# Edge scores of a graph attention: from indicator rows over 512 columns to four two-row matmuls in four PSUM banks

## Chip, cores and metric

One Trainium2 chip. The program runs on all 8 of its cores, each with two of the 16 batches, and no core talks to another. The metric is the device time of the slowest core in microseconds (us), the median of several runs.

## What is computed

A graph attention of four iterations runs over each batch, and behind it a selective scan with a gate. In the attention each pair (i, j) of 128 nodes has an edge type 0 to 4 in `adj`, and its score is a sum of a query part of i and a key part of j, both of them by type:

```python
for t in range(T_ITER):                      # 4 iterations
    cmd = _lin(q_base, w_qt[t], b_qt[t])
    xc = x_ctx * var_drop
    pl = _lin(x_loc, w_pl, b_pl)
    pc = _lin(xc, w_pc, b_pc)
    x_joint = jnp.concatenate([x_loc, xc, pl * pc], axis=-1)
    q = _lin(x_joint, w_q, b_q)
    k = _lin(x_joint, w_k, b_k) * _lin(cmd, w_pk, b_pk)[:, None, :]
    v = _lin(x_joint, w_v, b_v) * _lin(cmd, w_pv, b_pv)[:, None, :]
    for i in range(n_types):                 # types 1 to 4 count
        w1, w2 = (wes[i - 1, :d], wes[i - 1, d:])
        s = (q @ w1)[:, :, None] + (k @ w2)[:, None, :]
        edge_score = edge_score + jnp.where(adj == i, s, 0.0)
    e = jnp.where(edge_score > 0, edge_score, ALPHA * edge_score)
    logits = jnp.where(adj_pos, e, jnp.float32(-9000000000000000.0))
    prob = jax.nn.softmax(logits, axis=-1)
    message = jnp.einsum('bij,bjd->bid', prob, v)
    x_ctx = _lin(jnp.concatenate([xc, message], axis=-1), w_mu, b_mu)
```

After it come, per batch: an input projection with a causal convolution of four taps and SiLU, a layer norm, projections, a clipped state recurrence over 128 steps for 256 x 16 states, a gate and an output projection. All of it is float32.

## The kernel before

The two batches of a core (`B` = 2) and the four iterations make eight **slots**, n = 0 to 7; slot n is iteration n // 2 of batch n % 2. Slot n needs the context of slot n - 2, so two chains are interleaved. Each engine runs its instructions in the order in which they are written, and semaphores join the engines. Nothing is scheduled by a tool: the order around the change is the order of the code.

One slot, with the names of the tiles: TensorE multiplies the context `XC` by `wpc` (`third_part`), VectorE makes `PP` from it and from `PL` (`joint`). TensorE then makes the score rows from `XT`, `XC` and `PP` with the folded weights `AREP` (`score_rows`, three matmuls): four query rows (partitions 0 to 3, one per type) and four key rows (partitions 64 to 67, `KROW`). ScalarE adds the bias to the query rows and puts them in `L` (`left_rows`), while VectorE adds a bias to the key rows, spreads each over its own 64 of 256 columns by a multiplication with an indicator (`RI`, loaded by DMA as `ind`), and does so for both halves of the 128 keys (`right_rows`). The other rows of `L` are ones and those of `RI` indicators, so that one matmul of 68 rows by 256 columns gives query + key for four types and 64 keys. Two of them (`scores`) add to a mask that a matmul of the identity with `NM` wrote before: a very large negative number wherever the edge isn't of that type. VectorE then takes the maximum over the four types (`edge_half`, twice, to `ES`), the leaky slope (`EL`), the row maximum (`nmax`), ScalarE the exponential (`EX`), VectorE the inverse sums (`rsum`) and probabilities (`PR`). TensorE turns them (`turn`), ScalarE copies them to `PT`, and `context` multiplies them with the values `U`, which go there by `value_tokens`, `VT` (ScalarE) and `values`. `next_context` (VectorE) makes `XC` of slot n + 2. `kept_context` adds the part of the old context into the same bank.

Small preparations for the scan are spread over the slots ("folds"): in slot 2 a step weight (`step_fold`, matmuls of 16 rows; `WX` and `WXG` on VectorE), in slot 3 the final fold (`last_bias`, `F1`, `F2`), in slots 4 and 5 the layer norm's gain and offset (`WXC`, `PB`).

The first slot waits for weights from DMA and for the folds of the score weights: `gk` and `pkb` matmuls, copied into `AREP` and `row_bias`. After slot 7 come the convolutions (`condition`, `convolve`: banks 2 and 3), gates and the scan, whose units (`TRI`,`E`; `Y`,`BITS`; `HI`) the change does not touch.

PSUM before: banks 0 and 1 scores, 2 and 3 score rows, 4 and 5 values, 6 and 7 contexts. `bank` in a row stands for any of them.

## Time and profile before

| | |
|---|---|
| median of 3 runs | 108.48 us (108.39 to 108.55) |
| profiled execution | 107.99 us |
| its span, slowest core (core 5) | 106.2 us (all cores 102.8 to 106.2) |
| busy: TensorE, VectorE, ScalarE, GpSimd | 94.6, 72.4, 38.2, 39.9 us |
| chain that ended last | PE 69%, DVE 12%, DMA 11% |
| mean granted TensorE clock, core 5 | 0.927 of 2.4 GHz |

The span runs from the first to the last instruction; 1.8 us of the profiled execution lie around it. PE is TensorE's matmuls, PEld its weight loads, DVE VectorE, ACT ScalarE, POOL GpSimd. A float32 matmul stands in the records as two passes, so "x2" is one matmul. Until about 15 us the weights arrive; the slots run from there to about 56 us; the scan takes the rest.

### The profile page before, as it was taken

The page shows a single profiled execution, that of the slowest core. Times are in us where ns is not written, and L with a number is a line of the kernel's source. Part 1 is how long each engine was busy: PE and PEld are TensorE (multiplying, and loading weights), DVE is VectorE, ACT ScalarE, POOL GpSimd, SP SyncE. Part 2 cuts the span into 40 slices and gives each one's busy share as a digit, 9 for nine tenths or more (in the row PEclk, how much of TensorE's full clock was granted, in tenths as well). Part 3 has the DMA queues.
Part 4 walks back from the last instruction along what each step waited for, and adds up shares of the span by engine and source line. Part 5 has one row for each costly group of instructions (what it writes and reads, how often), then busy time and mean ns, then how long its engine had stood idle before and what let it go on. Part 6 is the DMA issues. An engine that isn't in the chain of part 4 may idle for free.

```text
span 106.2 us, 1869 instructions; the slowest of 8 cores (102.8 to 106.2 us)
## 1 busy us (share of the span) xinstructions
PE 94.6 (89%) x659; PEld 69.4 (65%) x659; DVE 72.4 (68%) x229; ACT 38.2 (36%) x107; POOL 39.9 (38%) x54
## 2 busy tenths in 40 slices
PE   6974849999998999999999879997979999999961
PEld 2543539978877899888779557674636667557530
DVE  5130212567889788878677793698999996568781
ACT  5002001224343553453432933352229893242200
POOL 3000030000059000000003279999958976376530
PEclk9996555579999999999999999999999999999996
DMA  2898996000000000000000000000000000000001
GB/s 72 145 138 243 328 266 226 35 0 0 9 0 0 0 3 0 6 0 0 0 0 0 0 0 6 0 0 3 0 0 6 0 3 0 0 6 0 0 0 49
DMA packets 2305, 4.11 MB, mean 39 GB/s; under 512 B 276, under 2 KB 1444, under 8 KB 2296
## 3 DMA queue, kind: packets, MB, share of 16 engines
q1 hardware_dynamic: 1728, 3.41, 11.3%
q10 hardware_dynamic: 568, 0.58, 3.4%
q8 instruction: 5, 0.08, 0.3%
q14 instruction: 4, 0.03, 0.1%
HBM read 3.86 MB, written 0.13 MB: 38 GB/s over the span
## 4 chain that ended last, share of the span: by engine, by line
PE 69%; DVE 12%; DMA 11%; issue 3%; SPq 2%; POOL 1%; DVEq 0%
PE bank L278 67%; DMA W<-w 11%; DVE V L903 3%; SPq L260 2%; DVE rest L623 1%; DVE p L839 1%; DVE ES L694 1%; POOL E L248 1%; PE bank L410 1%; DVE WXG L620 1%; DVE CT L617 1%; DVE inv L826 1%; DVE HI L253 1%; PE bank L545 0%; SPq L264 0%
## 5 line engine op out<-in xcount | busy, mean ns | idle before, releaser
L903 DVE TENSOR_TENSOR_SCAN V<-bank,HI 128x128 f32<-128x128 f32 x64 | 22.3, 400 | 7.0 <-PE bank L278 7.0
L253 POOL TENSOR_TENSOR HI<-V,CR 128x512 f32<-128x512 f32 x15 | 20.2, 1356 | 7.8 <-DVE V L903 7.8
L278 PE MATMUL bank<-TRI,E 128*128 128x128 f32 x128 | 18.5, 288 | 0.7 <-POOL E L248 0.6
L278 PEld LDWEIGHTS bank<-TRI,E 128*128 128x128 f32 x128 | 15.6, 191 | 4.1 <-issue 2.8
L968 ACT ACTIVATE HI<-bank 128x512 f32<-128x512 f32 x16 | 9.6, 598 | 19.5 <-PE bank L278 19.3
L278 PE MATMUL bank<-Y,BITS 48*128 48x512 bf16 x32 | 9.8, 382 | 0.1
L278 PE MATMUL bank<-RI,L 68*128 68x256 f32 x32 | 9.6, 426 | 0.0
L278 PE MATMUL bank<-XC,W 128*128 128x128 f32 x44 | 9.6, 301 | 0.0
L694 DVE TENSOR_REDUCE ES<-bank 128x64 f32<-128x256 f32 x16 | 6.8, 425 | 3.8 <-PE bank L278 3.6
L1134 POOL TENSOR_SCALAR root_of<-mv 128x1 f32<-128x1 f32 x2 | 0.5, 225 | 22.5 <-DVE mv L784 22.4
L278 PE MATMUL bank<-idle 128*128 128x512 bf16 x21 | 7.8, 515 | 1.0 <-DVE idle L625 1.0
L278 PE MATMUL bank<-HI,W 128*32 128x128 f32 x128 | 6.6, 284 | 1.5 <-POOL HI L253 1.4
L278 PEld LDWEIGHTS bank<-XC,W 128*128 128x128 f32 x44 | 7.1, 203 | 1.2 <-DVE XC L623 0.8
L248 POOL TENSOR_TENSOR E<-XN,BT 128x512 f32<-128x512 f32 (+1 forms) x7 | 7.2, 1061 | 1.5 <-DVE BT L617 1.5
L623 DVE SCALAR_TENSOR_TENSOR RI<-bank,row_bias,RI 4x256 f32<-4x256 f32 x16 | 7.0, 477 | 0.8 <-PE bank L278 0.3
L278 PE MATMUL bank<-XT,W 128*128 128x128 f32 (+1 forms) x22 | 5.3, 327 | 1.7 <-DMA W<-w 1.7
L278 PEld LDWEIGHTS bank<-RI,L 68*128 68x128 f32 x32 | 6.0, 207 | 1.1 <-issue 0.5
L278 PEld LDWEIGHTS bank<-HI,W 128*32 128x32 f32 x128 | 2.6, 108 | 5.9 <-POOL HI L253 2.8
L1108 POOL COPY RI<-RI 68x512 f32<-68x512 f32 x2 | 1.2, 608 | 13.2 <-DMA RI<-ind 13.2
L1110 POOL TENSOR_SCALAR nA<-nA 128x16 f32<-128x16 f32 x1 | 0.3, 284 | 14.2 <-ACT nA L968 14.2
L968 ACT ACTIVATE E<-XN,BT 128x160 f32<-128x160 f32 x16 | 5.5, 416 | 0.0
L968 ACT ACTIVATE L<-bank,row_bias 4x128 f32<-4x128 f32 x8 | 2.9, 358 | 6.9 <-PE bank L278 6.9
(156 smaller groups left out, 172.3 us busy)
## 6 DMA issues: line engine op xcount, KB each, us to landing
ROWS<-rows SPq DMA_DIRECT2D x1, 912.0 KB, 10.8
W<-w SPq DMA_DIRECT2D x2, 256.0 KB, 6.6
W<-w SPq DMA_DIRECT2D x1, 512.0 KB, 11.6
W<-w SPq DMA_DIRECT2D x1, 384.0 KB, 9.5
W<-w SPq DMA_DIRECT2D x1, 320.0 KB, 10.6
W<-w SPq DMA_DIRECT2D x1, 192.0 KB, 11.6
W<-w SPq DMA_DIRECT2D x1, 160.0 KB, 7.7
RI<-ind ACTq DMA_DIRECT2D x1, 136.0 KB
```

Of the source, the lines that this page charges most:

```text
L248: return e.tensor_tensor(E[:, u, first * P:(first + groups) * P].rearrange("p (g n c) -> p g n c", n=NST, c=CG), x4, b4, ALU.mult)
L253: return e.tensor_tensor(HI[:, u, :].rearrange("p (g t) -> p g t", g=GU), V[:, u % NV, :].rearrange("p (g t) -> p g t", g=GU), CR[:, u // ...
L260: sp.dma_start(W[:, a:b], w128[:, a:b]).then_inc(s[f"w{i}_loaded"], 16)
L278: return nc.tensor.matmul(o, a, b, start=start, stop=stop, **k)
L410: nc.tensor.transpose(bank[U_BANK[n % B]][:, TP], PR[:, n, :], ident).then_inc(s["p_turned"], 1)
L617: return nc.vector.tensor_tensor(o, a, b, op)
L620: return nc.vector.tensor_scalar(o, a, s1, s2, op0) if op1 is None else nc.vector.tensor_scalar(o, a, s1, s2, op0, op1)
L623: return nc.vector.scalar_tensor_tensor(out=o, in0=a, scalar=sc, in1=b, op0=op0, op1=op1)
L694: nc.vector.tensor_reduce(ES[:, n, half * HALF:(half + 1) * HALF], bank[S_BANK[half]][:, S_COLS[n % B]].rearrange("p (k j) -> p j k", k=TY ...
L903: x = nc.vector.tensor_tensor_scan(V[:, u % NV, gs], bank[u % NBANKS][:, gs], HI[:, u, gs], 0.0, ALU.max, ALU.min)
L968: return nc.scalar.activation(o, i, f, bias=bias, scale=scale, **k)
L1108: nc.gpsimd.tensor_copy(RI[:, b, :], RI[:, B, :]).then_inc(s["ind_copied"], 1)
```

## The change

Each edge type now gets its own pair of rows and its own PSUM bank. The score rows come out at partitions 32k (query of type k + 1) and 32k + 1 (its key), for k = 0 to 3: 98 weight columns of `AREP` instead of 68. `L` holds query and ones, `R` ones and key, both of 98 partitions and 128 columns: a scale and a bias per partition (`left_scale`, `left_bias`, `right_scale`, `right_bias`) turn the unwanted row into ones. `RI`, its DMA and its copies are gone. Both read the same bank now, and `R` waits for `L`. `scores` is four matmuls of two rows by 128 columns, each at a row offset of 32k and into bank k. One reduction of VectorE (`edges`) reads all four banks.

The score rows move into the context banks (6 and 7), the convolutions into the value banks (4 and 5). `row_bias` becomes a product with weights of 128 columns (`edge_w`), accumulated from query and key bias.

Some orders change with it. On TensorE all three score-row matmuls stand together, the kept context moves behind the masks of the next slot, the folds behind the scores, and `condition` behind `context`. On VectorE the fold copies move from before the reduction to behind `next_context`. The memset of `AREP` goes to GpSimd.

```diff
             def score_rows(n, c):
-                return mm(bank[R_BANK[n % B]][0:LROWS, 0:S], AREP[:, c, n, :], parts(n)[c], c == 0, c == 2)
+                return mm(bank[C_BANK[n % B]][0:RROWS, ROW], AREP[:, c, n, 0:RROWS], parts(n)[c], c == 0, c == 2)
...
             def scores(n):
                 b = n % B
-                if n in folds:
-                    folds[n](1)
                 pe.wait_ge(s["l_ready"], n + 1)
-                for half in range(2):
-                    pe.wait_ge(s["r_ready"], 2 * n + half + 1)
-                    mm(bank[S_BANK[half]][:, S_COLS[b]], L[:, b, :], r_half(R, b, half), False, True).then_inc(s["s_product"], 1)
+                pe.wait_ge(s["r_ready"], n + 1)
+                for k in range(TYPES):
+                    own = slice(QUAD * k, QUAD * k + 2)
+                    x = mm(bank[k][:, S_COLS[b]], L[own, b, :], R[own, b, :], False, True)
+                x.then_inc(s["s_product"], 1)
...
-                for half in range(2):
-                    mm(bank[S_BANK[half]][:, S_COLS[b]], ident_bf, NM[:, b, half].rearrange("p k j -> p (k j)"), True, False)
+                for k in range(TYPES):
+                    mm(bank[k][:, S_COLS[b]], ident_bf, NM[:, b, k, :], True, False)
...
+            pe.wait_ge(s["edge_w_ready"], 2)
+            mm(bank[6][:, 109:109 + SLOTS], edge_w[:, 0, :], w("bq").broadcast_to((P, SLOTS)), True, False)
+            mm(bank[6][:, 109:109 + SLOTS], edge_w[:, 1, :], pkb[:], False, True).then_inc(s["key_fold_product"], 1)
...
+            ts(left_bias[:], bank[6][:, 109:109 + SLOTS], left_scale[:, 0:1], right_scale[:, 0:1], ALU.mult, ALU.add).then_inc(s["row_bias_ready"], 1)
+            ts(right_bias[:], bank[6][:, 109:109 + SLOTS], right_scale[:, 0:1], left_scale[:, 0:1], ALU.mult, ALU.add).then_inc(s["row_bias_ready"], 1)
...
             def right_rows(n):
...
                 v.wait_ge(s["rows_product"], n + 1)
+                v.wait_ge(s["l_ready"], n + 1)
...
-                for half in range(2):
-                    stt(r_half(R, b, half)[KROW:LROWS].rearrange("p (k j) -> p k j", k=TYPES),
...
+                ts(R[0:RROWS, n % B, :], bank[C_BANK[n % B]][0:RROWS, ROW], right_scale[0:RROWS, 0:1], right_bias[0:RROWS, n:n + 1],
+                   ALU.mult, ALU.add).then_inc(s["r_ready"], 1)
+
+            def edges(n):
+
+                v.wait_ge(s["s_product"], n + 1)
+                nc.vector.tensor_reduce(ES[:, n, :], scored[:, :, S_COLS[n % B]].rearrange("p k j -> p j k"), AX.X, ALU.max
...
             def left_rows(n):
                 act.wait_ge(s["rows_product"], n + 1)
-                a_(L[0:TYPES, n % B, :], bank[R_BANK[n % B]][0:TYPES, 0:S], ACT.Identity, bias=row_bias[0:TYPES, n:n + 1]).then_inc(s["l_ready"], 1)
+                a_(L[0:RROWS, n % B, :], bank[C_BANK[n % B]][0:RROWS, ROW], ACT.Identity, bias=left_bias[0:RROWS, n:n + 1],
+                   scale=left_scale[0:RROWS, 0:1]).then_inc(s["l_ready"], 1)
```

TensorE before, from the scores of slot 4 to the row product of slot 5 (`RI,L` are the scores, `NM,BITS` the masks, `XC,W` the third part and then the kept context, `WX,W` half of a fold):

```order
L278 MATMUL bank<-RI,L 128x256 x2
L278 MATMUL bank<-PT,U 128x128
L278 MATMUL bank<-W,VT 128x128
L278 MATMUL bank<-XT,AREP 68x128
L278 MATMUL bank<-NM,BITS 128x256 x2
L278 MATMUL bank<-XC,W 128x128
L278 MATMUL bank<-XC,AREP 68x128
L278 MATMUL bank<-XC,W 128x128
L278 MATMUL bank<-WX,W 128x48
L278 MATMUL bank<-PP,AREP 68x128
```

And now, the same stretch (`R,L` are the scores; of the two `XC,W` the first is the third part in this slot):

```order
L288 MATMUL scored<-R,L 128x128 x4
L288 MATMUL bank<-WX,W 128x48 x2
L288 MATMUL bank<-PT,U 128x128
L288 MATMUL bank<-W,VT 128x128
L288 MATMUL scored<-NM,BITS 128x128 x4
L288 MATMUL bank<-XC,W 128x128 x2
L288 MATMUL bank<-XT,AREP 98x128
L288 MATMUL bank<-XC,AREP 98x128
L288 MATMUL bank<-PP,AREP 98x128
```

The fold stands behind the scores and ahead of the context (`PT,U`), and nothing but row matmuls is left between the third part and the last row product.

VectorE before, in slot 4, from the key rows to the row maximum:

```order
L623 SCALAR_TENSOR_TENSOR RI<-bank,row_bias,RI 4x256 x2
L623 SCALAR_TENSOR_TENSOR WXC<-bank,WXG 128x48 x2
L694 TENSOR_REDUCE ES<-bank 128x64 x2
L623 SCALAR_TENSOR_TENSOR XC<-bank,W,MB 128x128
L623 SCALAR_TENSOR_TENSOR EL<-ES 128x128
L704 TENSOR_REDUCE nmax<-EL 128x1
```

And now:

```order
L638 TENSOR_SCALAR R<-bank,right_scale,right_bias 98x128
L714 TENSOR_REDUCE ES<-scored 128x128
L641 SCALAR_TENSOR_TENSOR XC<-bank,W,MB 128x128
L641 SCALAR_TENSOR_TENSOR WXC<-bank,WXG 128x48 x2
L641 SCALAR_TENSOR_TENSOR EL<-ES 128x128
L723 TENSOR_REDUCE nmax<-EL 128x1
```

The two `WXC` operations have moved from ahead of the reduction to between it and the leaky slope. The same holds for the copies of slots 2, 3 and 5.

## Rows read from the trace of the kernel before

**Rows 1.** The page's slices: tenths busy, clock in tenths, GB/s moved.

```profile
PE   6974849999998999999999879997979999999961
...
PEclk9996555579999999999999999999999999999996
...
GB/s 72 145 138 243 328 266 226 35 0 0 9 0 0 0 3 0 6 0 0 0 0 0 0 0 6 0 0 3 0 0 6 0 3 0 0 6 0 0 0 49
```

**Rows 2.** Timeline of VectorE, slots 5 to 6: start, length (us), engine, operation, idle before.

```profile
43.82 0.85 DVE L694 TENSOR_REDUCE ES<-bank 128x64 f32<-128x256 f32 x2 [0.22 <-PE bank L278]
44.71 0.35 DVE L623 SCALAR_TENSOR_TENSOR XC<-bank,W,MB 128x128 f32<-128x128 f32 x1
44.98 0.28 DVE L623 SCALAR_TENSOR_TENSOR EL<-ES 128x128 f32<-128x128 f32 x1
45.29 0.29 DVE L704 TENSOR_REDUCE nmax<-EL 128x1 f32<-128x128 f32 x1
45.64 0.35 DVE L623 SCALAR_TENSOR_TENSOR PP<-bank,W,PL 128x128 f32<-128x128 f32 x1
...
46.66 0.88 DVE L623 SCALAR_TENSOR_TENSOR RI<-bank,row_bias,RI 4x256 f32<-4x256 f32 x2
47.99 0.86 DVE L694 TENSOR_REDUCE ES<-bank 128x64 f32<-128x256 f32 x2 [0.46 <-PE bank L278]
```

**Rows 3.** Timeline of ScalarE in the same slot.

```profile
45.61 0.40 ACT L968 ACTIVATE EX<-EL,nmax 128x128 f32<-128x128 f32 x1 [0.64 <-DVE nmax L704]
...
46.52 0.36 ACT L968 ACTIVATE L<-bank,row_bias 4x128 f32<-4x128 f32 x1 [0.41 <-PE bank L278]
47.19 0.46 ACT L968 ACTIVATE VT<-bank,pvb,pv 128x128 f32<-128x128 f32 x1 [0.31 <-PE bank L278]
```

**Rows 4.** Timeline of TensorE in the same slot.

```profile
45.12 0.49 PE L278 MATMUL bank<-XC,W 128*128 128x128 f32 x2
...
46.05 0.44 PE L278 MATMUL bank<-PP,AREP 128*68 128x128 f32 x2
...
47.29 1.10 PE L278 MATMUL bank<-RI,L 68*128 68x256 f32 x4
```

**Rows 5.** Timeline of TensorE in the scan: four matmuls in column strips, then the next.

```profile
86.10 0.43 PE L278 MATMUL bank<-HI,W 128*32 128x128 f32 x8
86.46 1.16 PE L278 MATMUL bank<-TRI,E 128*128 128x128 f32 x8
```

**Rows 6.** Timeline of TensorE: matmuls of 48 columns, then the next.

```profile
57.36 0.58 PE L278 MATMUL bank<-WXC,XST 128*128 128x48 f32 x4
57.78 1.96 PE L278 MATMUL bank<-WIN,X 128*128 128x256 f32 x8
```

**Rows 7.** Timeline of VectorE: folds of slots 2 and 4.

```profile
32.24 0.97 DVE L620 TENSOR_SCALAR WXG<-WX,W 128x48 f32<-128x48 f32 x2
...
39.35 0.32 DVE L623 SCALAR_TENSOR_TENSOR WXC<-bank,WXG 128x48 f32<-128x48 f32 x2
```

**Rows 8.** Timeline of VectorE: reductions of slots 0 (second half), 1 and 2.

```profile
22.53 0.42 DVE L694 TENSOR_REDUCE ES<-bank 128x64 f32<-128x256 f32 x1 [0.43 <-PE bank L278]
...
26.02 0.85 DVE L694 TENSOR_REDUCE ES<-bank 128x64 f32<-128x256 f32 x2 [0.46 <-PE bank L278]
...
30.70 0.85 DVE L694 TENSOR_REDUCE ES<-bank 128x64 f32<-128x256 f32 x2 [0.40 <-PE bank L278]
```

**Rows 9.** Timeline of TensorE in slot 2: a fold of 16 rows, then the row product.

```profile
28.17 0.39 PE L278 MATMUL bank<-W 16*128 16x16 f32 x2
28.49 0.44 PE L278 MATMUL bank<-PP,AREP 128*68 128x128 f32 x2
```

**Rows 10.** Timeline of TensorE at the start: key folds, bias product, scores of slot 0.

```profile
15.80 1.32 PE L278 MATMUL bank<-gk,W 128*128 128x32 f32 x6
17.06 0.20 PE L278 MATMUL bank<-pkb,W 128*4 128x8 f32 x2
...
20.58 1.91 PE L278 MATMUL bank<-RI,L 68*128 68x256 f32 x4
```

More of the change, by code:

```diff
@@ L81, in sb @@
             return ctx.enter_context(nc.sbuf_tensor(name, shape, dt))
-        bank = [ctx.enter_context(nc.psum_tensor(f"bank{i}", [P, 512], F32)) for i in range(8)]
+        scored = ctx.enter_context(nc.psum_tensor("scored", [P, TYPES, 512], F32))
+        bank = [scored[:, i, :] for i in range(TYPES)] + [ctx.enter_context(nc.psum_tensor(f"bank{i}", [P, 512], F32))[:] for i in range(TYPES, 8)]
         W = sb("W", [P, WIDE])
@@ L214, in build_program, with conv, columns @@
         block = ctx.enter_context(nc.Block())
-        S_BANK, R_BANK, U_BANK, C_BANK = (0, 1), (2, 3), (4, 5), (6, 7)
-        S_COLS = [slice(b * TYPES * HALF, (b + 1) * TYPES * HALF) for b in range(B)]
+        U_BANK, C_BANK = (4, 5), (6, 7)
+        S_COLS = [slice(b * S, (b + 1) * S) for b in range(B)]
+        ROW = slice(3 * S, 4 * S)
         PC, TP, VP = slice(P, 2 * P), slice(2 * P, 3 * P), slice(3 * P, 4 * P)
-        CONV_BANK, PROJ_BANK = R_BANK, C_BANK
-        R = RI[:, 0:B]
-        def r_half(t, b, half):
-            return t[:, b, half * TYPES * HALF:(half + 1) * TYPES * HALF]
+        PROJ_BANK = C_BANK
+        def conv(b):
+            return bank[U_BANK[b]][:, 2 * S:2 * S + DI]
+        def columns(t, r):
+            return t.rearrange("p n (k r) -> p n k r", r=QUAD)[:, :, :, r]
         def e_engine(u):
@@ L433, in context, with prepare @@
                 mm(bank[C_BANK[n % B]][:, 0:S], U[:, n, :], PT[:, n, :], False, True).then_inc(s["context_product"], 1)
-            front_early(0)
+            def prepare(n):
+                masked(n + 1)
+                if n not in folds:
+                    kept_context(n)
+                third_part(n + 1)
+                if n in folds:
+                    kept_context(n)
+            masked(0)
             third_part(0)
-            pe.wait_ge(s["row_bias_ready"], 2)
             for n in range(SLOTS - 1):
@@ L444, in _ @@
                 scores(n)
+                if n in folds:
+                    for c in range(OC):
+                        folds[n](c)
                 if n > 0:
@@ L577, in _ @@
             context(SLOTS - B)
+            condition(0)
             scores(SLOTS - 1)
@@ L762, in _ @@
                 right_rows(n)
+                if n == SLOTS - 1:
+                    next_context(n - 1)
+                edges(n)
+                if 0 < n < SLOTS - 1:
+                    next_context(n - 1)
                 if n in folds:
                     folds[n]()
-                if n == SLOTS - 1:
-                    next_context(n - 1)
-                for half in range(2):
-                    edge_half(n, half)
-                if 0 < n < SLOTS - 1:
-                    next_context(n - 1)
                 leaky(n)
@@ L1034, in _ @@
             act.wait_ge(s["conv_product"], 1)
-            a_(TH[:], bank[CONV_BANK[0]][:, 0:DI], ACT.Tanh, scale=0.5).then_inc(s["conv_tanh"], 1)
+            a_(TH[:], conv(0), ACT.Tanh, scale=0.5).then_inc(s["conv_tanh"], 1)
             keep_values(SLOTS - 1)
```

120 lines of the change are left out of this document (56 added, 64 removed).

## The prediction

> **What bounds the kernel now.** I read the page's slices first [rows 1]: through the attention slots the TensorE row is near 9 and looks like the bound. That row misleads, because a waiting matmul's neighbours overlap it in the records. So I read one plain slot (no fold in it) engine by engine. On VectorE [rows 2] slot 5's reduction starts at 43.82 and slot 6's at 47.99: a period of 4.17. In between: reduction 0.89 to XC, XC 0.27, EL 0.31, nmax 0.32 to EX on ScalarE [rows 3], 1.05 through exp, inverse sum and PR to the key rows RI at 46.66, 0.63 from there to the score matmul at 47.29 [rows 4], 0.70 from it to the next reduction. These add up to 4.17 and hold no slack. TensorE waits for PP (46.05) and for RI (47.29). So the slot is **one chain of latencies**, and what counts is the length of that chain. A second chain runs beside it: XC, matmul XC,W at 45.12, PP at 45.64, PP,AREP at 46.05, L at 46.52. It has room now, because RI starts at 46.66 whether or not L is finished.
>
> **A plain slot afterwards.** Time 0 is the start of the reduction.
> Reduction: one of 512 elements instead of two of 256. A reduction of 128 elements takes 0.29 and one of 256 takes 0.43 [rows 2], so 0.14 per 128 and 0.70 for 512. Bounds: 0.70 and, should each bank cost its own start, the two old ones, 0.85. I take 0.70; the same elements are read in the same way.
> Then XC at 0.73, ready for TensorE at 1.14. Four masks (0.21 together, as many columns as the old two), the kept context (0.22) and the third part come in turn from 0.76: third part at 1.19, PP at about 1.64.
> From PP on the path is now serial, and this is what the change adds. PP 0.35 and 0.06 to the matmul; 0.47 to L [rows 3, 4] and 0.02 more for 98 weight columns instead of 68; L with a scale beside the bias takes 0.46, the duration of VT, which has both, against 0.36 for the old L [rows 3] (bounds 0.36 and 0.46; I take the upper, the form is VT's). R waits for L, because both read the same bank: 0.04, and 0.32 for a 128-column operation between nmax's 0.29 and PP's 0.35 [rows 2]. That leaves 0.12 to the score matmuls.
> **Score matmuls**: four of 128 columns, two rows each, in four row strips. Nothing in the trace runs four row strips. The nearest row is HI,W: four matmuls in four column strips, eight passes, and the next group starts 0.36 later (86.10 to 86.46) [rows 5], where eight passes one after another would take 8 times 0.11. If row strips overlap like that, the reduction follows as after one stalled matmul, 0.52 (45.12 to 45.64) [rows 2, 4], plus 0.03. If they don't, weight loads set the pace: passes of 48 columns come 0.105 apart (four from 57.36 to 57.78) [rows 6], so six more passes add 0.6. I take 0.55, the lower end; HI,W is the only row with strips at all.
> The Trainium skill, TensorE: Matmul & The Clock Gate, section Measured speedup vs the span model, says that matmuls in different row groups run at once and gives 3.07 times for four of 32 rows. No run here shows it yet; it speaks for 0.55.
> PP to reduction: 0.41 + 0.49 + 0.46 + 0.04 + 0.32 + 0.12 + 0.55 = 2.39, rounded up to 2.41 for the waits between. The plain slot is 1.64 + 2.41 = **4.05 against 4.17**. The shorter reduction, the eviction of key rows (0.88 to 0.32) and the earlier scores save over 0.8 in work, but most of it is eaten by the L, R sequence, which was parallel.
>
> **Where folds moved.** On VectorE the fold copies stood between RI and the reduction, where it waited 0.46 anyway [rows 2]. Now they stand between XC and EL. EL and PP move back by their length; PP has only some 0.05 of room (nmax would end at 1.59, the third part is there at 1.64).
> Slot 2: two copies, 0.4, then WXG (0.97 for two [rows 7]) behind nmax, so PP at 2.7: 5.1. Slot 3: the final fold (0.5 of TensorE) now precedes context, XC slips to 0.81, a small add 0.17: 4.25. Slot 4: two WXC, 0.32 together [rows 7], less the 0.05: 4.35. Sum 13.7. Before, the three slots took 43.82 - 30.70 = 13.12 [rows 2, 8]. **+0.6.** Slot 5: one copy of 0.2: 4.2, no change.
> On TensorE the opposite: the slot with the 16-row fold was 30.70 - 26.02 = 4.68 [rows 8], since each fold matmul between the rows cost 0.32 (28.17 to 28.49) [rows 9]. In the new place it lies beside the reduction: 4.05, **-0.6**. Of these 0.32 two weight passes explain 0.21, and 0.1 is left.
> The Trainium skill, TensorEngine Tiling (Array Packing), section Key Properties, says that changing the tiling mode drains the array. The trace agrees as far as those 0.1 go. By this rule the new scores change the mode twice in each slot, 14 times; both changes fall in waits (scores wait for R, context for PT), so the sum stays; were they on the path, it would be 0.1 to 0.2 per slot, 1 us in all.
>
> **Start.** The bias product now uses weights of 128 columns in two f32 matmuls: four passes of 0.21, from six in 1.26 (15.80 to 17.06) [rows 10], less 0.13 for the one of four columns: +0.7. The 136 KB of indicator rows are no longer loaded; at the page's 226 to 328 GB/s in those slices [rows 1] this is up to 0.5 earlier for the weights that TensorE waits for, or nothing if the other queue was not in their way; I take 0.35. The memset of AREP goes to GpSimd, which idles there, and the small memsets take its place on VectorE, long before the first product. The two bias operations replace one copy; rows wait for them, and the masks and third part (0.43 each at 1.2 GHz) cover that. Slot 0 then starts 0.35 later, but its scores, 20.58 to the end of the last reduction at 22.95 (2.37) [rows 8, 10], shrink to about 0.85 + 0.70: -0.8. Behind it the chain to slot 1 is 0.94 + 2.41 = 3.35 against 3.07: +0.3. **Net -0.15.**
>
> **End.** From slot 6 on TensorE is the path. It saves 0.5 on the last scores (1.10 busy [rows 4] to 0.36 and the wait); the convolution shares a bank with the values now, its bias matmul moves in front of the scores and of the gate, and two mode changes cost 0.2. **-0.2.** The scan stage is unchanged.
>
> **Sum:** -0.15 - 0.6 + 0.6 + 0 - 0.2 = -0.35. The profiled execution took 107.99 for a span of 106.2; the median is 108.48, and I carry the difference over to it: **108.1**. A comparison can tell about 0.2% here, 0.22 us, so this lies just outside that edge.
>
> **Rivals.**
> Row strips run one after another (weight loads serial). Place: between R and the reduction, in each of the seven slots after the start. It decides from the point where the group takes over 0.6. Price 0.6 x 7 = 4.2: 112.3. Against: HI,W overlaps; for: its weights have 32 columns each, these 128. Chance 0.13.
> The serial pieces are longer than taken: a four-bank reduction at 0.85, R at 0.35 or later, mode changes in the path. 0.1 to 0.2 per slot, about +1.0: 109.1. This is the side "slower", and decides from 0.04 per slot on. Chance 0.16.
> TensorE's clock. The slowest core ran at 1.2 GHz until about 22 us and at 2.4 GHz from then on [rows 1]; it had been busy since the weights came. Afterwards it has holes there (waits for the bias, short scores), so the rise may come later. A plain f32 matmul costs 0.2 more at 1.2 GHz, a slot has about ten on TensorE, of which half are covered: +1.0: 109.1. Later in the kernel I expect no fall, as waits stay below 1 us. Chance 0.12.
> The serial pieces are shorter: L at 0.36, R at 0.29, the whole 0.5 of the load. 0.13 x 7 + 0.15, -1.1: 107.0. The likelier if the slots before were bound by TensorE after all. Chance 0.16.
> The forecast with its own range, 107.5 to 108.7: chance 0.43.
>
> **How the numbers follow.** Range 106.9 to 109.9: the forecast, the shorter and longer pieces and the clock; only serial strips (0.13) and a tail are left out. Of the forecast's 0.43, 0.27 is faster by over 0.2%, 0.12 within it, 0.04 slower; the shorter case is faster, the other three slower, of which 0.02 may end faster and 0.03 the same. Together: faster 0.45, same 0.15, slower 0.40.
>
> **What would show it.** The period of slots 5 and 6 on VectorE: 4.2 and 4.05; 4.7 if strips are serial. The four R,L matmuls starting within 0.05 of each other in each pass. The reduction at 0.70. R starting behind L and not behind PR. EL 0.4 behind XC in slots 2 and 4. The first slot's rows later by 0.3 to 0.7. The rise of the clock on each core. The forecast is wrong where L and R turn out not to be on the path, or where the slots are bound by TensorE's order.

## The result and the profile after

The changed kernel takes **111.75 us** (111.35 to 113.25) against 108.44 us (107.98 to 108.55) of the kernel before on the same chip: ratio **1.029** [1.023, 1.034], slower. The forecast was 108.1 with a range to 109.9. The profiled execution took 111.52, its span is 109.7 (core 6; all cores 102.5 to 109.7) against 106.2. All ratios below are to the kernel before, run beside the one in question. They count fast executions alone: left out is one in which a die's cores run over 1% longer at a lower clock, or that takes over 1.5% more than its kernel's fastest, which a late rise of the clock can do too; medians are of all executions (and e5_real_filler has no ratio).

The span grew by 3.5 us. From the reductions on VectorE the slowest cores give: start up to the reduction of slot 1, +1.53; the six periods from there to the reduction of slot 7, +1.55; behind it +0.45. From slot 1 on the slot periods (start of a reduction to start of the next) agree within 0.02 us on all eight cores of each of the two kernels, so they are a sharper measure than the total:

| slot | 1 | 2 | 3 | 4 | 5 | 6 | sum | behind slot 7's reduction |
|---|---|---|---|---|---|---|---|---|
| before | 4.68 | 4.88 | 4.20 | 4.05 | 4.17 | 4.94 | 26.92 | 53.26 |
| forecast | 4.05 | 5.1 | 4.25 | 4.35 | 4.2 | 4.05 | | |
| after | 4.27 | 5.53 | 4.88 | 4.44 | 4.37 | 4.97 | 28.46 | 53.71 |

The page's slices of after, beside [rows 1]: TensorE's clock rises one slice later, and TensorE has more slices below 9.

```profile
PE   6962789999986898898999987999788999999961
...
PEclk9996555557999999999999999999999999999996
```

**The plain slot.** VectorE, then ScalarE, then TensorE in slot 1 of core 6 (start, length, engine, operation, idle before). They answer to [rows 2], [rows 3] and [rows 4].

```profile
27.55 0.69 DVE L714 TENSOR_REDUCE ES<-scored 128x128 f32<-128x512 f32 x1 [0.71 <-PE scored L288]
...
29.23 0.35 DVE L641 SCALAR_TENSOR_TENSOR PP<-bank,W,PL 128x128 f32<-128x128 f32 x1 [0.21 <-PE bank L288]
...
29.78 0.29 DVE L638 TENSOR_SCALAR PR<-EX,rsum 128x128 f32<-128x128 f32 x1
30.70 0.41 DVE L638 TENSOR_SCALAR R<-bank,right_scale,right_bias 98x128 f32<-98x128 f32 x1 [0.64 <-ACT L L986]
31.82 0.69 DVE L714 TENSOR_REDUCE ES<-scored 128x128 f32<-128x512 f32 x1 [0.71 <-PE scored L288]
```

```profile
30.14 0.46 ACT L986 ACTIVATE L<-bank,left_bias,left_scale 98x128 f32<-98x128 f32 x1 [0.59 <-PE bank L288]
```

```profile
29.64 0.46 PE L288 MATMUL bank<-PP,AREP 128*98 128x128 f32 x2
...
31.26 0.50 PE L288 MATMUL scored<-R,L 2*128 2x128 f32 x8 [0.38 <-DVE R L638]
31.56 0.51 PE L288 MATMUL bank<-W 16*128 16x16 f32 x4
```

PP starts 1.68 into the slot; then PP to its matmul 0.41, to L 0.50, L to R 0.56, R to scores 0.56, scores to reduction 0.56: 4.27. VectorE is idle 0.64 in front of R, and the one who ends that wait is L, not TensorE. That is the serial pair, L and then R.

**Slot 2**, VectorE, GpSimd and TensorE:

```profile
32.80 0.24 DVE L747 COPY WX<-W 128x64 f32<-128x64 f32 x1
32.96 0.18 DVE L749 COPY WX<-bank 128x32 f32<-128x32 f32 x1
33.06 0.67 DVE L641 SCALAR_TENSOR_TENSOR EL<-ES 128x128 f32<-128x128 f32 x1
...
33.97 0.89 DVE L638 TENSOR_SCALAR WXG<-WX,W 128x48 f32<-128x48 f32 x2
34.78 0.34 DVE L641 SCALAR_TENSOR_TENSOR PP<-bank,W,PL 128x128 f32<-128x128 f32 x1
```

```profile
31.71 1.26 POOL L1129 TENSOR_TENSOR TE<-SMALL 5x512 f32<-5x512 f32 x1
32.93 2.48 POOL L1133 TENSOR_TENSOR WIN<-W,ROWS 128x256 f32<-128x256 f32 x4
```

```profile
35.17 0.46 PE L288 MATMUL bank<-PP,AREP 128*98 128x128 f32 x2 [1.05 <-DVE PP L641]
```

EL takes 0.67 here and 0.28 in every slot where GpSimd is idle. GpSimd runs TE and WIN all through the piece in which VectorE now has six operations between XC and PP (two WX, EL, nmax, two WXG); before, the two WX stood in front of the reduction. TensorE waits for that PP too, and for longer than anywhere else in the slots: 1.05 us.

**Slot 3**, TensorE, VectorE and ScalarE:

```profile
38.83 1.03 PE L288 MATMUL bank<-XC,W 128*128 128x128 f32 x4
39.70 0.38 PE L288 MATMUL bank<-XT,AREP 128*98 128x128 f32 x2
```

```profile
38.42 0.35 DVE L641 SCALAR_TENSOR_TENSOR XC<-bank,W,MB 128x128 f32<-128x128 f32 x1 [0.38 <-PE bank L288]
...
39.35 0.35 DVE L641 SCALAR_TENSOR_TENSOR PP<-bank,W,PL 128x128 f32<-128x128 f32 x1
```

```profile
38.87 0.45 ACT L986 ACTIVATE F<-bank 128x128 f32<-128x128 f32 x2
```

XC waits 0.38 for a context that stands behind the final fold. And the kept context of a folded slot stands ahead of the next rows and waits for F (ready at 39.32; it starts at 39.37 in the merged row above). So the row products start at 39.70, and PP, which started at 39.35, is multiplied at 40.13: 0.78 later, where the plain slot has 0.41.

### The profile page after: what moved, and what is told of

The parts are those of the page before. It is cut to its first block, busy times and chain, and to the rows that moved or that the text cites. A ratio compares the mean times of both kernels' runs of the same rounds, so it can differ in the third digit from the quotient of the medians.

```text
span 109.7 us, 1968 instructions; the slowest of 8 cores (102.5 to 109.7 us)
## 1 busy us (share of the span) xinstructions
PE 94.9 (87%) x707; PEld 69.5 (63%) x707; DVE 66.3 (60%) x226; ACT 38.8 (35%) x107; POOL 41.0 (37%) x54
## 4 chain that ended last, share of the span: by engine, by line
PE 61%; DVE 16%; DMA 10%; issue 4%; ACT 3%; SPq 2%; POOL 1%; DVEq 0%
PE bank L288 32%; PE scored L288 27%; DMA W<-w 10%; DVE V L921 3%; ACT L L986 3%; DVE ES L714 3%; DVE R L638 2%; SPq L270 2%; DVE rest L641 1%; DVE p L857 1%; POOL E L258 1%; DVE CT L635 1%; DVE WXG L638 1%; DVE inv L844 1%; DVE HI L263 1%
## 5 line engine op out<-in xcount | busy, mean ns | idle before, releaser
L921 DVE TENSOR_TENSOR_SCAN V<-scored,HI 128x128 f32<-128x128 f32 x64 | 22.3, 400 | 7.0 <-PE scored L288 7.0
L288 PE MATMUL scored<-TRI,E 128*128 128x128 f32 x128 | 18.5, 288 | 0.7 <-POOL E L258 0.6
L288 PEld LDWEIGHTS scored<-TRI,E 128*128 128x128 f32 x128 | 15.6, 191 | 4.1 <-issue 2.7
L986 ACT ACTIVATE HI<-scored 128x512 f32<-128x512 f32 x16 | 9.6, 597 | 19.5 <-PE scored L288 19.3
L288 PE MATMUL scored<-Y,BITS 48*128 48x512 bf16 x32 | 9.8, 382 | 0.1
L714 DVE TENSOR_REDUCE ES<-scored 128x128 f32<-128x512 f32 x8 | 5.5, 692 | 5.8 <-PE scored L288 5.8
L288 PE MATMUL scored<-idle 128*128 128x512 bf16 x21 | 7.9, 521 | 1.0 <-DVE idle L643 1.0
L986 ACT ACTIVATE L<-bank,left_bias,left_scale 98x128 f32<-98x128 f32 x8 | 3.7, 458 | 9.5 <-PE bank L288 9.5
L638 DVE TENSOR_SCALAR R<-bank,right_scale,right_bias 98x128 f32<-98x128 f32 x8 | 3.3, 410 | 5.7 <-ACT L L986 4.6
L288 PE MATMUL scored<-R,L 2*128 2x128 f32 x64 | 4.7, 338 | 2.1 <-DVE R L638 2.1
```

The costliest lines, as they stand in the source:

```text
L288: return nc.tensor.matmul(o, a, b, start=start, stop=stop, **k)
L638: return nc.vector.tensor_scalar(o, a, s1, s2, op0) if op1 is None else nc.vector.tensor_scalar(o, a, s1, s2, op0, op1)
L714: nc.vector.tensor_reduce(ES[:, n, :], scored[:, :, S_COLS[n % B]].rearrange("p k j -> p j k"), AX.X, ALU.max).then_inc(s["es_ready"], 1)
L921: x = nc.vector.tensor_tensor_scan(V[:, u % NV, gs], bank[u % NBANKS][:, gs], HI[:, u, gs], 0.0, ALU.max, ALU.min)
L986: return nc.scalar.activation(o, i, f, bias=bias, scale=scale, **k)
```

## The experiments

### Is the order L, then R the price?

**e1_r_free**: R is made from XT in SBUF, so that it need not wait for L. The scores lack the key part.

```diff
                 v.wait_ge(s["rows_product"], n + 1)
-                v.wait_ge(s["l_ready"], n + 1)
-                ts(R[...], bank[C_BANK[n % B]][0:RROWS, ROW], right_scale...
+                ts(R[...], XT[0:RROWS, n % B, :], right_scale...
```

> The changed kernel, but R is made from XT in SBUF, so that it waits neither for L nor for its bank; the scores then lack the key part. Theory (the L, R sequence is what the slots lost): R starts with L or before, the plain slot falls from 4.27 to about 3.75, slots 1 to 6 together from 28.46 to about 25.5, the time from 111.75 to about 108.5. Rival (the slots are bound by TensorE's order or by the fold copies, R merely starts late): slots stay above 27.5, time above 110.8. The clock's rise is untouched by both.

Measured 109.18 us (107.47 to 110.22) beside 108.28 of the kernel before, ratio 0.999 [0.993, 1.006]. Slots 3.83, 5.53, 4.43, 3.99, 3.92, 4.97: four of them shorter by 0.44 or 0.45, slots 2 and 6 by nothing, so that the sum is 26.67 where 25.5 was expected. The order costs 0.44 per slot where the slot hangs on it. R takes 0.35 here instead of 0.41, but it ends 0.11 before L (core 0), so its other source does not make the slot shorter. Taking away the wait alone was not tried: L and R would then read the same partitions of one bank at once.

**e6_before_r_waits**: the same wait put into the kernel before.

```diff
                 v.wait_ge(s["rows_product"], n + 1)
+                v.wait_ge(s["l_ready"], n + 1)
```

> The kernel before with one wait more: the eviction of the key rows (RI) also waits for that of the query rows (L), as the change makes R wait for L. Nothing else is changed. Theory (the order L, then R is what the change adds to the chain from PP to the scores): in slot 5 of before RI started at 46.66 behind PR and L ended at 46.88, so RI starts 0.25 to 0.3 later and each of the seven slots is longer by that: the slots from ES1 to ES7 sum to 26.9 + 1.6 = 28.5 (plain slot 4.45), the tail +0.2, time 110.2 (109.6 to 110.6). Rival (the slots are bound by TensorE's own order, and the evictions have room): the slots stay at 26.9, time 108.4.

Measured 112.22 us (111.75 to 114.12), ratio **1.031** [1.024, 1.038]: this one wait costs the kernel before as much as the whole change. Slots 5.99, 4.92, 4.63, 4.38, 4.49, 4.94, in sum 29.35 where 28.5 was expected. Slots 3 to 5 grow by 0.43, 0.33 and 0.32, about as expected, slots 2 and 6 hardly at all (0.03 and 0.00); slot 1 grows by 1.31, over half of the whole, which was not expected. The rows show why (VectorE, then GpSimd, core 3):

```profile
31.14 0.88 DVE L623 SCALAR_TENSOR_TENSOR RI<-bank,row_bias,RI 4x256 f32<-4x256 f32 x2 [1.01 <-ACT L L969]
32.05 1.13 DVE L729 COPY WX<-W 128x64 f32<-128x64 f32 x1
...
33.32 0.75 DVE L695 TENSOR_REDUCE ES<-bank 128x64 f32<-128x256 f32 x2
```

```profile
31.85 1.25 POOL L1113 TENSOR_TENSOR TE<-SMALL 5x512 f32<-5x512 f32 x1
```

The copy that took 0.20 before now starts 0.20 after TE and takes 1.13: it ends 0.08 after TE does, and with it the reduction is late.

### Do the row strips overlap?

**e7_one_strip**: all four score matmuls read the rows of type 1 (the scores leave out the rows of the other types).

```diff
-                    own = slice(QUAD * k, QUAD * k + 2)
+                    own = slice(0, 2)
```

> The changed kernel, but all four score matmuls read the two rows of type 1 (one row strip, partitions 0 and 1); each still writes its own bank. The scores of types 2 to 4 are therefore left wrong, the work is the same in shape and number. Theory (the four strips overlap in the changed kernel, and the strips are what gives it): the eight passes follow one another, R,L takes 0.8 to 1.0 instead of 0.50, R to reduction 0.4 to 0.6 longer, slots sum to 28.5 + 6 x 0.5 = 31.5, time 111.7 + 3.5 = 115 (114 to 116.5). Rival (the overlap comes from the different banks, or from two-row weights being loaded fast whatever the strip): unchanged, 111.7, R,L still 0.50. A side effect to watch: TensorE's records are fuller in slot 0, and the rise of the granted clock may move.

Measured 119.58 us (117.23 to 121.97), ratio 1.086 [1.074, 1.099]. TensorE of core 1:

```profile
30.07 1.12 PE L288 MATMUL scored<-R,L 2*128 2x128 f32 x8 [0.38 <-DVE R L638]
31.04 0.51 PE L288 MATMUL bank<-W 16*128 16x16 f32 x4
```

In slot 1 the scores take 0.97 to the next matmul in place of 0.30 (31.26 to 31.56 in after); in slot 5, where the next matmul has 128 rows, they take 1.05 in place of 0.44. Slots 1, 5 and 6 are longer by 0.60 to 0.62: the rival's price of 0.6 was right, its condition was not met. The Trainium skill, TensorE: Matmul & The Clock Gate, section Measured speedup vs the span model, gives 3.07 times for four groups of 32 rows; for two rows each the traces show 0.97 / 0.30 = 3.2 and 1.05 / 0.44 = 2.4, so they agree in kind. Seven slots at 0.6 make 4.2 of the 7.8 us; the rest lies mostly in stretches at half clock, see below.

### The folds

**e4_folds_wait**: VectorE's fold copies stand behind R, where it waits 0.71 for the scores; TensorE's folds behind the values; the kept context ahead of the context in folded slots, so that the next rows don't wait for it.

```diff
+                if n - 1 in folds:
+                    folds[n - 1]()
                 edges(n)
                 if 0 < n < SLOTS - 1:
                     next_context(n - 1)
-                if n in folds:
-                    folds[n]()
```

> The changed kernel with the fold copies of VectorE moved from behind XC into the wait between R and the reduction of the next slot, and the fold matmuls of TensorE from ahead of the context product to behind the values. Theory (the new places of the folds cost 1.2 us over slots 2 to 5: they hold up XC and EL): slots 2 to 5, 19.22 now, come near 4 x 4.27 = 17.1, time about 109.7. Rival (L and R are later than anything the folds hold up, so they are covered): no gain except WXG's 0.9 in slot 2, time 111.

Measured 109.26 us (107.48 to 110.81) beside 108.28 of the kernel before, ratio 1.001 [0.996, 1.007]. Slots 4.27, 4.36, 4.52, 4.31, 4.31, 4.98 = 26.75: 1.71 less than after, and 0.17 less than before. So the new places of the folds cost more than the 1.54 that the slots had lost. The order of L and R is a second price of about the same size (e1: 1.79); the two together are more than the loss, since the shorter reduction (0.69 for 0.85) and the shorter scores give time back.

### What holds slot 2?

**e15_pool_later**: GpSimd's TE moves to the start, each of its four WIN products behind an R of slots 3 to 6. **e18_r_free_pool** is e1 with the same, **e17_before_pool** the kernel before with it.

```diff
                 for k in range(TAPS):
+                    pool.wait_ge(s["r_ready"], k + 4)
                     tt(WIN4[:, k, :], ...
```

> The changed kernel with GpSimd's side work moved out of slot 2: TE at the start, each of the four WIN products behind an R of slots 3 to 6, where VectorE waits for the scores anyway. Complete. Theory (in slot 2 GpSimd and VectorE block each other: EL took 0.67 there against 0.28, WXG 0.89 against 0.39 where nothing ran on GpSimd, and since the change these stand in front of PP): EL 0.28, WXG 0.4 to 0.5, slot 2 (5.53) shorter by 0.7 to 0.9, the other slots as before, sum 27.6 to 27.8, time 0.8 less than the changed kernel: 110.8. Rival (those durations are VectorE's own, read from queueing): slot 2 stays at 5.53.

> The version in which R is made from XT and does not wait for L (its scores lack the key part), with GpSimd's side work moved in the same way. In the version without the move, slots 1, 3, 4, 5 were each 0.44 shorter and slot 2 not at all (5.53). Theory (in slot 2 the copy WX waited for GpSimd's TE, 0.59 against 0.20, and ate the 0.44): slot 2 now 5.53 - 0.44 - 0.8 = 4.3, slots 24.6 to 25.5. Rival (something in TensorE's order holds slot 2): slot 2 no shorter than in the run before this one.

> The kernel before with GpSimd's side work moved in the same way. Complete. Theory: WXG there takes 0.97 in front of PP in slot 2 ([rows 7]); without GpSimd beside it 0.4, so slot 2 (4.88) is 0.4 to 0.5 shorter and the time 108.0, faster than the kernel before by 0.4%. Rival (the row product had room in that slot): no difference.

e15: 110.43 us (110.40 to 110.71), ratio 1.017 [1.012, 1.022]; slot 2 is 4.58 in place of 5.53, the others are unchanged. e18: 108.48 us beside 108.75, ratio 0.987 [0.981, 0.993]; slot 2 is 4.23, so of the two parts together (0.95 + 0.44 = 1.39) 1.30 comes once GpSimd is out of the way. e17: slot 2 is 4.39 in place of 4.88, its time 108.43 us, ratio 0.999 [0.995, 1.003]: half a microsecond less in the slots of all cores, and no more than noise in the total. Slot 2 of e15, VectorE, core 2:

```profile
32.86 0.28 DVE L641 SCALAR_TENSOR_TENSOR EL<-ES 128x128 f32<-128x128 f32 x1
...
33.38 0.39 DVE L638 TENSOR_SCALAR WXG<-WX,W 128x48 f32<-128x48 f32 x2
```

EL 0.28 for 0.67, WXG 0.39 for 0.89. Also the 0.97 of [rows 7], on which the forecast of this slot was built, was a blocked WXG: in e17 it takes 0.39.

### The start

**e3_bias_early**: the query part of the bias product moves to the folds of the query weights, where TensorE waits for DMA.

```diff
+            mm(bank[5][:, 16:16 + SLOTS], edge_w[:, 0, :], w("bq").broadcast_to((P, SLOTS)))...
...
-            mm(bank[6][:, 109:109 + SLOTS], edge_w[:, 0, :], w("bq").broadcast_to((P, SLOTS)), True, False)
```

> The changed kernel, but the query bias product stands with the query folds, where TensorE waits for weights, and only the key one stays behind the key folds. Theory (both products lie on the path of every core's start): 0.43 us less on every core, time 111.3. Rival (it lies beside a wait for weights or only shifts the clock's rise against the work): no change beyond noise.

Measured 110.64 us, ratio 1.023 [1.015, 1.032]. From the first product with XT to the first mask 2.55 us, 2.98 in after and 2.38 in before: a gain of 0.43.

The slowest core also hides a gain at the start. The first product with XT starts at 11.81 on the mean of the eight cores (13.73 in before), but at 14.62 on the last one (14.82 on before's slowest). The mean is 11.8 to 13.0 in after and all its variants and 13.7 to 14.6 in before and its three; that the load of the indicators is no longer there would explain it, but no run shows it alone. So on the mean core the reduction of slot 1 comes 0.65 earlier than in before, and the mean span grew by only 1.3 us (104.5 to 105.8), while on the slowest core it comes 1.53 later.

Much of the rest of the start hangs on TensorE's clock. It stands at 1.2 GHz on every core early in slot 0 and rises to 2.4 GHz in slot 0 or 1. In the kernel before it rose at most 5.5 us after the first mask on all eight cores. In after it rose 2.9 to 4.0 us behind it on five cores and 8.1 to 9.2 us on three, core 6 among them; between first mask and reduction of slot 1 lie 8.6 us where it rises early and 9.95 where late. Four runs ask why.

**e2_warm_slot0** puts an idle bf16 matmul of 512 columns in front of the scores of slot 0 and one behind its values, **e5_real_filler** f32 matmuls of real data in the same places. **e14_dense_slot0** lets the scores of slot 0 read 98 rows each instead of two (they then hold all types at once). **e13_before_hole** makes RI wait for L in slot 0 of the kernel before.

```diff
+                if n == 0:
+                    stay_warm(1, 5)            # e5: mm(bank[5][:, 0:P], w("wpl"), XT[:, 0, :])
                 scores(n)
...
-                    own = slice(QUAD * k, QUAD * k + 2)
+                    own = slice(0, RROWS) if n == 0 else slice(QUAD * k, QUAD * k + 2)
```

> The changed kernel with two idle matmuls of 512 columns more, in the holes of slot 0 (ahead of the scores and behind the values). Theory (the slowest core is slow because its clock rises late, and it rises late because TensorE does little in slot 0): fewer cores rise after 22 us, the slowest core gains about 1 us, the median core nothing or loses 0.1 to 0.3; time near 110.8. Rival (the rise has nothing to do with slot 0, the slowest core is chance or DMA): spread of the cores as before, time 111.7 to 112.2.

> The changed kernel with two more f32 matmuls of 128 columns on real data (the weights wpl and XT, result unused) in slot 0: one ahead of the score matmuls, one between values and masks, where TensorE waits. The run before this one, with bf16 matmuls of zeros in the same places, left the late rise of the clock as it was (110.56, rise up to 9.3 us after the first mask). Theory (what TensorE multiplies there makes the difference: zeros did not count, f32 data does): no core rises later than 6 us after the first mask, as in the kernel before, time 110.6 or less. Rival (a few hundred ns of filler do not alter it, whatever the data): again three or more cores rise 8 to 9.5 us after the first mask, time 111 to 112. Slots from ES1 to ES7 28.46 in both cases.

> The changed kernel, but in slot 0 alone each of the four score matmuls reads all 98 rows of L and R instead of two (the scores of the first slot are therefore left wrong); they can't overlap then and TensorE works for about as long as in the kernel before (1.9 us at 1.2 GHz). Theory (TensorE's clock rises late in the changed kernel because the two-row scores of slot 0 leave its array nearly idle just there): no core rises later than 5.6 us after the first mask, as in the kernel before; NM to ES1 9.3 to 9.7 on every core (8.6 early plus some 1.0 for the longer scores), time 111.0 to 112. Rival (the wait for L and R in front of the scores is the cause, and two rows are as good as 98): some cores still rise 8 to 9.5 us after the first mask, with NM to ES1 near 10.9. The slots from ES1 to ES7 stay at 28.46 in both.

> The kernel before, with RI waiting for L in slot 0 alone: a short hole in TensorE's work ahead of the first dense scores. Theory (the thin scores, not the hole, make the clock rise late): all cores rise within 5.6 us of the first mask, ES1 0 to 0.3 later than in the kernel before, slots 26.9, time 108.3 to 108.7. Rival (the hole is enough): in some cores the clock rises 8 us or more after the first mask, as it did in one core of the run in which RI waits in every slot, and ES1 is 1 to 1.5 later there; time 108.5 to 110, by whether the core that is slowest anyway is hit.

| run | scores of slot 0 | TensorE in front of them | cores with a rise over 6.5 us after the first mask |
|---|---|---|---|
| before, e17 | dense | nearly no wait | 0 and 0 of 8 |
| e13, e6 | dense | waits for L, RI | 4 and 1 of 8 |
| e14 | dense, 98 rows | waits for L, R | 0 of 8 (latest 6.2) |
| after, e3, e4, e15 | two rows | waits for L, R | 3, 2, 4 and 6 of 8 |
| e11, e12, e16 | two rows | waits for L, R | 3, 4 and 4 of 8 |
| e1, e18, e8 | two rows | R does not wait for L | 3, 6 and 1 of 8 |
| e7 | two rows, one strip | waits for L, R | 3 of 8 |
| e2, e5 | two rows | wait filled | 5 and 4 of 8 |

My theory that the thin scores (two rows) alone do it fell with e13: late rises come with dense scores (68 rows) too, once a wait of TensorE stands in front of them. In e13 the two cases stand side by side, core 3 (late) and core 5 (early):

```profile
21.12 0.63 PE L278 MATMUL bank<-PP,W 128*128 128x128 f32 x2
21.67 2.04 PE L278 MATMUL bank<-RI,L 68*128 68x256 f32 x4
```

```profile
20.76 1.10 PE L278 MATMUL bank<-RI,L 68*128 68x256 f32 x4 [0.42 <-DVE RI L623]
```

On core 5 the clock had risen before and the wait is 0.42. On core 3, still at 1.2 GHz, it is only 0.12: the scores start 0.55 behind the matmul in front of them, 0.43 in before. The median of e13 was 109.73 us beside 108.39, but the interval of the ratio (1.001 [0.996, 1.006]) holds no change; whether it shows in the total depends on which core is hit. Nor is the wait alone the cause: filled in e2 (110.56 us, ratio 1.021 [1.010, 1.033]) and e5 (lowest time 110.61) the rise was as late. e14 (111.91 us, ratio 1.025 [1.017, 1.032]) had no core over 6.2. So thin scores and the wait each go with late rises, and what decides on a single core stays open.

The clock could also fall back later. In e7, where two-row passes take about 1 us of each slot, it fell on every core once or twice behind slot 1 and rose again at 35 to 65 us; on six cores the fall came 2.3 to 3.2 us behind a wait of 1.02 us in slot 2, and on core 6 once more at 61.77, behind 3.7 us of which the records show TensorE busy for 3.67. One core of e14 fell too, at 33.37, behind the wait of slot 2, which is 1.05 us as in after and ends at 31.30 (core 3: busy us by engine, then the granted clock):

```profile
30.00:34.00 4.00, 2.56 (x23) 2.02 (x22) 2.53 (x8) 1.58 (x5) 1.68 (x5) 0.92 0.00 0
```

The prediction had expected no fall, as waits would stay below 1 us. In after itself, where TensorE waits 1.05 in slot 2 as well, no core fell.

### Repaired versions

**e8_all**, **e12_repairs**, **e16_repairs_pool** and **e11_key_bank** combine e3 and e4 with a convolution that no longer waits for the last value bank; e8 and e11 also write the key rows a second time in the other context bank, so that R need not wait for L.

```diff
+                if n in APART:
+                    key_rows(n, c)
...
+            condition(1)            # bank 3, ahead of the last turn
             turn(SLOTS - 1)
             turn_convolved(0)
             context(SLOTS - 1)
-            condition(1)
```

> A repaired version of the changed kernel, complete: fold copies of VectorE in the wait ahead of the reduction of the next slot, kept context ahead of the context, the query bias product moved to the query folds, the key rows a second time in the other context bank (slots 0 to 3, 5 and 6), so that R need not wait for L, and the convolution of batch 1 in bank 3 ahead of the last turn. Theory (each of these was on the path, and they add up): slots as without L's wait and with folds covered, 3.85 to 4.1 each, sum 24.3 to 25.3 against 28.46; the first mask 0.4 earlier; tail 53.3; time 106.8 (106.0 to 107.8), faster than both kernels. Rival (three more matmuls of key rows per slot put TensorE on the path: 3 x 0.22 = 0.66 in place of the 0.44 won): slots sum 26.5 to 27, time 108.5 to 109.5. Second rival (the late clock rise decides): slots as in the theory, but start 1.2 to 2 later than in the kernel before, time 108.

> The changed kernel with the fold copies of VectorE in the wait ahead of the next reduction, the kept context ahead of the context, the query bias product at the query folds, and the convolution of batch 1 in bank 3 ahead of the last turn. R still waits for L. Complete. From the runs so far: slots 26.75 (as with the folds moved alone), first mask 0.43 earlier, tail 53.37, so 1.7 + 0.4 + 0.35 = 2.5 off the changed kernel: 109.2 where the slowest core's clock rises late, 108.0 where it rises early; median 108.7 (107.8 to 109.5). Rival (one of the moves is paid for elsewhere, for instance the convolution ahead of the last turn): 110 to 111.

> As the run before it, with the key rows of slots 2, 5 and 6 a second time in the other context bank, so that R there doesn't wait for L; the part of them that needs only XT is issued ahead of the masks, since in the version with key rows for six slots TensorE was late with the last row product (PP was ready at 46.09, PP,AREP came at 46.41). Complete. Theory (TensorE's order was what ate the gain there): slots 3.96, 4.36, 4.52, 4.06, 4.13, 4.97 = 26.0, time 0.75 less than the run before it: 108.0 (107.1 to 108.8). Rival (the second products cost what the wait gives): slots 26.6 to 26.9, no difference to the run before it.

> The repaired version (folds in the wait, kept context ahead of context, bias product early, convolution ahead of the last turn; R waits for L) with GpSimd's side work moved. Complete. Theory: EL and PR of slot 2 take 0.28 in place of 0.44 and 0.68, sum of slots 26.84 - 0.3 to 0.5 = 26.4, time 0.4 less than without the move: 108.0 (107.3 to 108.8), 0.3 to 0.5% faster than the kernel before. Rival (other waits cover them): 108.4, no difference.

| run | us | ratio | slots | behind slot 7 |
|---|---|---|---|---|
| e8_all | 109.28 | 1.002 [0.996, 1.007] | 4.18, 4.72, 4.59, 4.28, 4.35, 4.97 | 53.37 |
| e12_repairs | 108.36 | 0.997 [0.993, 1.001] | 4.14, 4.58, 4.52, 4.31, 4.32, 4.97 | 53.38 |
| e11_key_bank | 108.50 | 0.998 [0.993, 1.003] | 3.93, 4.76, 4.52, 4.35, 4.43, 4.97 | 53.36 |
| e16_repairs_pool | 110.05 | 1.015 [1.007, 1.024] | 4.14, 4.58, 4.52, 4.31, 4.32, 4.97 | 53.38 |

The medians of the kernel before beside them were 108.57 (e8), 108.39 (e12, e11) and 108.75 (e16). e12 undoes the loss and no more. e8 was expected at a sum of 24.3 to 25.3 and has 27.09, e11 at 26.0 and has 26.96, against 26.84 in e12: the second key rows gain nothing. In e11 they shorten slot 1 to 3.93 as expected, but not slots 4 and 5, and slot 2 is longer (4.76 for 4.58): there TensorE is late. In e11, slot 5 (the rows being made are those of slot 6), core 0:

```profile
39.86 0.42 PE L290 MATMUL bank<-XT,AREP 128*98 128x128 f32 x2
40.12 0.39 PE L290 MATMUL scored<-NM,BITS 128*128 128x128 bf16 x4
40.34 0.44 PE L290 MATMUL bank<-XC,W 128*128 128x128 f32 x2
```

```profile
40.82 0.35 DVE L652 SCALAR_TENSOR_TENSOR PP<-bank,W,PL 128x128 f32<-128x128 f32 x1 [0.50 <-PE bank L290]
```

XC was finished at 39.80, its matmul starts at 40.34, and PP comes 2.06 into the slot, where e12 has it at 1.73 and the forecast had 1.64. From PP on the slot takes 2.37 in e11 and 2.59 in e12. So the freed R gives 0.22 here, half of what it gave in e1, and the later PP takes 0.33. In e8 it takes 2.55 in the slots with second products: nearly nothing is won. e16 has e12's slots to 0.02, where 0.4 less was expected, and is yet slower by its ratio; its profiled execution (108.63) does not show where, so this stays open.

## Why the prediction was wrong

The forecast took 0.35 off the span, and it grew by 3.5. The misses are 1.68 at the start, 0.19 in slot 1, 1.12 in slots 2 to 4 (where the folds moved), 0.20 in slot 5 and 0.68 from slot 6 on, in sum 3.9.

**The bound (right for the plain slots).** The plain slot is one chain of latencies through both engines: in slots 1, 3, 4 and 5 e1 took 0.44 out by one link alone, and e6 put 0.32 to 0.43 into slots 3 to 5 of the kernel before. That TensorE's high busy share misleads held, too, though e11 shows that its order comes next once R is free.

**The plain slot, 4.05 (wrong: 4.27).** The structure was right, the sizes of three links were not: R 0.41, not 0.32; L to R with 0.10 between them, not 0.04; and 0.15 from R to the scores, not 0.12. The first half, up to PP, was 0.04 longer. Taken right were the reduction (0.69 for 0.70), L (0.46 for 0.46) and the scores (0.56 for 0.55, strips overlapping). R's bounds were two operations of 128 columns with other operands; the kind that it has, two scalars per partition and a source in PSUM, was not in the trace. So the 0.22 turned a gain of 0.12 into a loss of 0.10.

**The folds, +0.6 (wrong: +1.72 in slots 2, 3, 4).** Within the slots this is the step that failed most, and it failed on every core. Slot 2: 5.53 for 5.1, 0.26 of it in front of PP. I had counted the two copies and EL at their free lengths and WXG at 0.97, without asking what GpSimd does at that moment. EL took 0.67 for 0.28; and the 0.97, too, was a length beside GpSimd (0.39 without it), so the forecast held half of the collision unseen. e15 prices the whole at 0.95 of the slot. Slot 3: 4.88 for 4.25; seen was the final fold ahead of the context (XC idle 0.38), overlooked that the kept context, now in front of the row products, waits for F, which costs 0.29 (from PP to the reduction 2.88, in the plain slot 2.59). Slot 4: 4.44 for 4.35, slot 5: 4.37 for 4.2: in both, the fold of TensorE ahead of the context held XC back by 0.15, which I had priced in slot 3 alone. These rows show it in slot 5 (TensorE, then VectorE).

```profile
46.11 0.50 PE L288 MATMUL scored<-R,L 2*128 2x128 f32 x8 [0.38 <-DVE R L638]
46.55 0.64 PE L288 MATMUL bank<-WX,W 128*128 128x48 f32 x4
47.03 0.45 PE L288 MATMUL bank<-PT,U 128*128 128x128 f32 x2
```

```profile
47.52 0.35 DVE L641 SCALAR_TENSOR_TENSOR XC<-bank,W,MB 128x128 f32<-128x128 f32 x1 [0.15 <-PE bank L288]
```

**Slot 1, -0.6 (-0.41)**: right in kind; the rest is the plain slot's error. **Slot 6** I named with 4.05 among the signs. It was 4.94 before and is 4.97, and no run that freed R or moved a fold changed it: it is no plain slot, as the part on the end itself had said.

**The start, -0.15 (wrong: +1.53 on the slowest core).** On the slowest core this is the largest miss of all, 1.68. Bias product +0.61 for +0.7. XT 0.20 earlier for 0.35, though cores differ by 4 us in this and the slowest is not the same from run to run. From the first mask to the end of slot 0's reduction 5.33 for 5.76, a gain of 0.43 for 0.8. The scores and the reduction shrank as forecast (1.56 for 1.55); lost are 0.38 in front of them, 0.15 of it the wait for R behind L, the rest between the masks and the last row product, where its cause stays open. From there to slot 1's reduction 4.62 for 3.07: +1.55 for +0.3. Of it 1.04 is the clock, since a core that rises early (core 4) needs 3.58; another 0.3 of the clock's price lies in the piece before (5.33 against 5.03 on core 4). These rows of core 6 answer to [rows 10] and [rows 8]; TensorE ran at 1.2 GHz here until 26.0.

```profile
16.74 0.57 PE L288 MATMUL bank<-W,edge_w 128*128 128x8 f32 x2
17.17 0.57 PE L288 MATMUL bank<-pkb,edge_w 128*128 128x8 f32 x2
17.60 0.59 PE L288 MATMUL scored<-NM,BITS 128*128 128x128 bf16 x4
...
21.37 0.81 PE L288 MATMUL scored<-R,L 2*128 2x128 f32 x8
```

```profile
22.24 0.69 DVE L714 TENSOR_REDUCE ES<-scored 128x128 f32<-128x512 f32 x1 [1.01 <-PE scored L288]
```

The clock was a rival at +1.0 with a chance of 0.12, set against the forecast as if only one could come. It came at somewhat more than its price (1.35), and on top of the longer pieces. What makes it rise late on one core and not on another is not shown.

**The end, -0.2 (wrong: +0.48 with slot 6).** The convolution's bias product of batch 1 now stands behind the last context and 0.62 long on the path; I had put its move among the 0.2 of mode changes.

```profile
59.76 0.69 PE L288 MATMUL bank<-TE,SMALL 5*128 5x256 f32 x2
60.38 0.71 PE L288 MATMUL scored<-X,W 128*128 128x128 f32 x4
```

Moved ahead of the last turn (e8, e12) it gives back 0.34.

**The rivals.** Serial strips: not met, priced right (0.60 to 0.62 measured in e7, 0.6 said). Longer serial pieces: met, by 0.2 per slot. Clock: met. Shorter pieces: no. Two rivals and the two missed steps (where the folds moved, and the end) all added on one side, and a range that reaches to each case alone (109.9) does not hold their sum.

## What to carry to other kernels

Where two evictions that ran side by side must now follow one another, put the sum of both, with 0.1 us between, in the chain first: here that pair cost 0.44 per slot, and the same wait in the old kernel cost 3%, over half of its time in the slots by pushing a copy behind an operation of GpSimd. When small work moves on VectorE, look up what GpSimd does in that stretch, and move it into a wait that stays a wait. Add up rivals that can come together.

## What the hardware showed that was not expected

VectorE and GpSimd can block one another for whole operations. A copy of 0.18 to 0.20 took 1.13 (e6) and ended with GpSimd's operation; EL took 0.67 for 0.28, WXG 0.89 for 0.39. It goes the other way too: in slot 2 of e6 EL started 0.01 ahead of a WIN product and kept its 0.28, and that product took 0.76 for 0.63. The operations that read PSUM (XC, PP, the reduction) kept their length beside GpSimd, and so did nmax (0.29). The Trainium skill, SBUF — State Buffer, section SBUF: two separate sides, describes this: the two engines share a pair of ports that an operation of GpSimd, or one of VectorE in a two-port mode or with two inputs from SBUF, holds for the whole instruction while the other waits. The traces agree for EL, which reads two inputs from SBUF, and nmax, which reads one; the modes of the others are not in the records.

A TENSOR_SCALAR from PSUM with two scalars per partition takes 0.41 for 128 columns, and 0.35 from SBUF (e1). With a wait or thin matmuls in slot 0, TensorE's clock rose late on some cores (a price of 1.35 us, 9.95 against 8.6). It could fall back to 1.2 GHz behind a wait of 1.05 us (e14), and in e7 once behind 3.7 us in which the records show TensorE busy for 3.67.
